# One matmul per sample in a column tile, for the feature products of a recommendation tower

## The diff under test

Each sample's 27 x 27 products are now a matmul of their own, with 32 weight columns and 27 moving columns, placed in one of four column tiles of the array by the sample's place in its group. Its result goes to the 32 partitions of that column tile. A segment's results lie side by side in one bank, 216 columns over all 128 partitions, and ScalarE copies them with one instruction. The five zero columns per sample are now written too, so the two clears of `diag` by VectorE and their semaphore go.

```diff
-OWN = (GS - 1) * W + SLOTS
...
             def read_products(t, s):
                 act.wait_ge(prod_full, SEGS * t + s + 1)
-                if s == 0 and t < 2:
-                    act.wait_ge(diag_ready, t + 1)
-                elif s == 0:
+                if s == 0 and t >= 2:
                     act.wait_ge(table_made, t - 1)
-                for i in range(GS):
-                    last = nc.scalar.activation(
-                        diag[t % 2][W * i:W * i + SLOTS, s * SEG_GROUPS * SLOTS:(s + 1) * SEG_GROUPS * SLOTS],
-                        prod_part(prod[s % 2], i), ACT.Copy)
-                last.then_inc(prod_read, 1)
+                nc.scalar.activation(diag[t % 2][:, s * SEG_GROUPS * SLOTS:(s + 1) * SEG_GROUPS * SLOTS],
+                                     prod[s % 2][:, 0:SEG_GROUPS * SLOTS], ACT.Copy).then_inc(prod_read, 1)
...
-            nc.vector.memset(diag[0][:, :], 0.0).then_inc(diag_ready, 1)
...
-            nc.vector.memset(diag[1][:, :], 0.0).then_inc(diag_ready, 1)
...
                 for g in range(SEG_GROUPS):
-                    at = t % FEAT_TILES * FT + (s * SEG_GROUPS + g) * P
-                    own = feats[:, at:at + OWN]
-                    group = feats[:, at:at + P]
-                    to = (g // BANK_GROUPS) * BANK + (g % BANK_GROUPS) * GS * SLOTS
-                    last = nc.tensor.matmul(prod[s % 2][0:OWN, to:to + GS * SLOTS], own,
-                                            group.rearrange("d (s w) -> d s w", w=W)[:, :, 0:SLOTS],
-                                            start=True, stop=True)
+                    for i in range(GS):
+                        at = t % FEAT_TILES * FT + ((s * SEG_GROUPS + g) * GS + i) * W
+                        last = nc.tensor.matmul(prod[s % 2][i * W:(i + 1) * W, g * SLOTS:(g + 1) * SLOTS],
+                                                feats[:, at:at + W], feats[:, at:at + SLOTS],
+                                                start=True, stop=True, tile_position=(0, i * W))
                 last.then_inc(prod_full, 1)
```

More of the change, by code:

```diff
@@ L166, in tower_program @@
         one_made = sem("one_made")
-        diag_ready = sem("diag_ready")
         picks_ready = sem("picks_ready")
@@ L700, in _ @@
             last.then_inc(l3_full, 1)
-def prod_part(buf, i):
-    return buf[W * i:W * i + SLOTS, :].rearrange("p (k r) -> p k r", k=SEG_BANKS)[:, :, 0:BANK_GROUPS * GS * SLOTS]\
-        .rearrange("p k (g r) -> p k g r", g=BANK_GROUPS)[:, :, :, i * SLOTS:(i + 1) * SLOTS]
 def kernel(**inputs):
```

## What the kernel has to compute

```python
e = jnp.stack([tbl_0[ids[:, 0]], ..., tbl_25[ids[:, 25]]], axis=1)
combined = jnp.concatenate((dense[:, None, :], e), axis=1)          # 2048 x 27 x 128
interactions = jnp.einsum('bfd,bgd->bfg', combined, combined)
iu, ju = jnp.triu_indices(27, k=1)
z = jnp.concatenate((dense, interactions[:, iu, ju]), axis=1)
h = jnp.concatenate([z, dense], axis=1)                             # 2048 x 607
h = jnp.maximum(h @ W_top1 + b_top1, 0.0)                           # 512
h = jnp.maximum(h @ W_top2 + b_top2, 0.0)                           # 256
y = h @ W_top3
```

## Baseline

| | |
|---|---|
| time, median of 3 runs | 399.65 us (399.64 to 399.71) |
| profiled execution: its own time | 398.92 us |
| profiled execution: span | 397.1 us |
| TensorE matmuls (PE) busy | 386.0 us, 97% |
| TensorE weight loads (PEld) busy | 374.3 us, 94% |
| GpSimd (POOL) busy | 277.6 us, 70% |
| VectorE (DVE) busy | 244.0 us, 61% |
| ScalarE (ACT) busy | 225.7 us, 57% |
| granted TensorE clock, mean of the span | 1.00 (2.4 GHz) |

### One profiled run, no edit

The page is one execution under the profiler, slowest core; times in us unless marked ns, Lnnn a source line. Parts: engine busy times, 40 slices in busy tenths (PEclk is TensorE's granted clock), DMA queues, the critical chain, the costliest instruction groups (busy, mean ns, idle before and its releaser), DMA issues.

```text
span 397.1 us, 8493 instructions
## 1 busy us (share of the span) xinstructions
PE 386.0 (97%) x3276; PEld 374.3 (94%) x3276; DVE 244.0 (61%) x684; ACT 225.7 (57%) x473; POOL 277.6 (70%) x296
## 2 busy tenths in 40 slices
PE   8998888999999999999999999999999999999998
PEld 7887878999999999999999999999999999999896
DVE  7899867373765838465583847558385746813421
ACT  3485757454663755466375546647564664747462
POOL 5777877777777777777777777777777777777000
PEclk9999999999999999999999999999999999999999
DMA  8998233333332323334333333323333222222000
GB/s 183 254 279 224 65 92 79 71 86 79 76 92 72 78 67 86 80 75 93 74 82 68 87 79 77 91 70 80 73 83 86 55 55 59 55 55 53 9 2 0
DMA packets 24596, 33.98 MB, mean 86 GB/s; under 512 B 8590, under 2 KB 18342, under 8 KB 24557
## 3 DMA queue, kind: packets, MB, share of 16 engines
q0 software_dynamic: 9216, 18.89, 19.7%
q1 hardware_dynamic: 13260, 14.41, 14.8%
q10 hardware_dynamic: 2080, 0.15, 0.5%
HBM read 33.41 MB, written 0.01 MB: 84 GB/s over the span
## 4 chain that ended last, share of the span: by engine, by line
PE 75%; POOL 16%; issue 5%; ACT 2%; DMA 2%; DVE 0%
PE side L558 23%; PE prod L588 22%; POOL rows L299 16%; PE mlp L606 10%; PE side L569 6%; PE mlp L617 6%; PE mlp L608 3%; PE mlp L625 2%; PE mlp L598 1%; DMA rows<-in_tbl,ids 1%; ACT diag L344 1%; PE prod L685 1%; ACT feats L327 1%; DMA ids<-in_gather_ids 1%; PE side L692 1%
## 5 line engine op out<-in xcount | busy, mean ns | idle before, releaser
L299 POOL DMA_INDIRECT rows<-in_tbl,ids x288 | 276.7, 961 | 89.2 <-issue 86.3
L441 DVE TENSOR_SCALAR onehot<-wanted,row_no 125x256 fp32r<-125x256 int32 (+1 forms) x528 | 163.5, 381 | 15.8 <-PE side L558 13.2
L344 ACT ACTIVATE diag<-prod 27x216 f32<-27x216 f32 x256 | 87.7, 342 | 134.0 <-PE prod L588 131.7
L558 PE MATMUL side<-onehot,table_hi 125*128 125x256 f32 x496 | 126.3, 293 | 1.7 <-DVE onehot L441 1.2
L558 PE MATMUL side<-onehot,table_lo 125*128 125x256 f32 x496 | 121.3, 283 | 0.0
L588 PE MATMUL prod<-feats 128*123 128x108 f32 x1024 | 119.7, 270 | 1.5 <-ACT feats L327 1.5
L588 PEld LDWEIGHTS prod<-feats 128*123 128x123 f32 x1024 | 115.3, 188 | 2.1 <-ACT feats L327 1.9
L469 DVE TENSOR_SCALAR h<-mlp,b_sb 128x128 f32<-128x128 f32 x86 | 24.9, 344 | 119.9 <-PE mlp L608 75.4
L558 PEld LDWEIGHTS side<-onehot,table_hi 125*128 125x128 f32 x496 | 94.6, 191 | 2.4 <-issue 2.4
L558 PEld LDWEIGHTS side<-onehot,table_lo 125*128 125x128 f32 x496 | 94.8, 191 | 0.0
L327 ACT ACTIVATE feats<-side 128x512 f32<-128x512 f32 (+1 forms) x80 | 78.6, 1022 | 1.2
(11 more groups left out here) (53 smaller groups left out, 130.4 us busy)
## 6 DMA issues: line engine op xcount, KB each, us to landing
wanted<-in_small_ids SPq DMA_DIRECT2D x56, 128.0 KB, 3.3
rows<-in_tbl,ids POOLq DMA_INDIRECT x288
feats<-in_tbl SPq DMA_DIRECT2D x7, 448.0 KB
dense<-in_dense_rows SPq DMA_DIRECT2D x16, 64.0 KB
w_sb<-in_w_pairs SPq DMA_DIRECT2D x1, 702.0 KB
table<-in_tbl SPq DMA_DIRECT2D x1, 560.0 KB
w_sb<-in_w SPq DMA_DIRECT2D x1, 512.0 KB
feats<-in_tbl SPq DMA_DIRECT2D x7, 52.0 KB
```

What stands on the lines that cost most here:

```text
L299: gp.indirect_dma_start(rows[:, q % SLOTS_OF_ROWS, f * D:(f + 1) * D], None, large_tables[g + f], bass.IndirectOffsetOnAxis(ap=ids[:, t, g ...
L344: last = nc.scalar.activation(diag[t % 2][W * i:W * i + SLOTS, s * SEG_GROUPS * SLOTS:(s + 1) * SEG_GROUPS * SLOTS], prod_part(prod[s % 2] ...
L441: made = nc.vector.tensor_scalar(onehot[v % 2][:, c - row_nos_at(h), :], wants, row_no[:, c:c + 1], None, ALU.is_equal)
L558: last = nc.tensor.matmul(look_bank(v)[:, 0:BS], part_of(part, k)[:, c * D:(c + 1) * D], onehot[v % 2][:, c, :], start=(c == 0 and part is ...
```

## Timing with the edit

The kernel now needs 1.6% less time.

| | before | after |
|---|---|---|
| time, median of 8 runs each | 399.63 us (398.92 to 399.71) | 392.9 us (392.0 to 394.02) |
| ratio, with its 95% interval | | 0.9839 (0.9825 to 0.9854) |
| profiled execution: own time, span | 398.92, 397.1 us | 393.36, 391.5 us |
| TensorE matmuls busy | 386.0 us, 97% | 346.5 us, 89% |
| ScalarE busy | 225.7 us | 167.9 us |

What follows compares the result with a forecast made beforehand. TensorE was taken to set the pace only just ahead of GpSimd's gathers, so savings count mainly in the tail: sooner turn, single copy and shorter last segments sum to about -5.5 us, giving 394 us, range 390 to 417.

Steps and rivals of the forecast that it cites:

- A quicker TensorE soon meets the gathers: Between 92 and 199 us: gathers need 22.4 us a tile, TensorE about 23.0, so most mid-kernel savings cannot reach the end.
- A slower TensorE is paid in full: Between 92 and 199 us TensorE sets the pace, busy for all 107 us, so any added TensorE time counts fully.
- A segment gets shorter only if the column tiles overlap; one after another an instruction costs 28 ns: Products' segments: 64 instructions break even at 27 ns each; serial ones cost 28 ns, no gain; overlap somewhat likelier than not.
- The estimate of 0.9 us: Products on TensorE: a segment's forecast time if loads and matmuls in different column tiles overlap, against 1.71 us before.
- The last rows are turned about 1 us sooner: In the tail: the turn of the last rows was forecast to come about 1 us earlier.
- One copy instead of four gives about 1 us on the chain: In the tail, at 371 us: four copies of 0.34 us per segment become one, saving about 1 us.
- The last tile's segments shrink by 3 to 4 us: In the tail: the last tile's four segments, together 7.3 us, were forecast to shrink by 3 to 4 us.
- The other side named in the prediction: TensorE-bound stretch: serial column tiles, 32 ns an instruction, 2.05 us a segment, add 16 us, about 415 us; slower: chance 0.43.

## Afterwards

### Why the prediction was right

The measured 392.9 us lie 1.1 us below the forecast of 394 us. The main cause: a segment of products takes 0.7 to 0.9 us of TensorE instead of 1.71 us because four column tiles work at the same time, and of the 39.5 us of TensorE's busy time that this saves only 6.7 us reach the end, because GpSimd's gathers, one every 1.25 us, ran without a break already before the change and hold the pace of the middle. The last gather ends at 367.5 us with the change and 367.6 us without; the span behind it fell from 29.5 to 24.0 us.

- **A quicker TensorE soon meets the gathers.** Right. With the change GpSimd and its issue time are 91% of the chain that ended last, and with 14 gathers left out the changed kernel took 376.15 us, 16.8 us less, against 14 x 1.25 = 17.5 us if each gather counted in full.
- **A slower TensorE is paid in full.** Right, as far as one run shows it. With the products' loops in the other order a segment took 0.13 us more than before the change, which 64 times makes 8.3 us; the kernel became 9.2 us longer, and its last gather ended at 367.0 us all the same.
- **A segment gets shorter only if the column tiles overlap; one after another an instruction costs 28 ns.** Right, and now shown. With the same instructions ordered so that eight samples in a row used one column tile, a segment took 1.84 us, 28.7 ns an instruction, and the kernel 408.59 us, slower than before. With the tiles alternating it is 11 to 15 ns (0.69 to 0.94 us a segment). The estimate of 0.9 us was at the long end of that. The 28 ns came from the weight load (32 of 123 columns of 107 ns); the 28.7 ns fit it, but no run changed the loads alone.

  The Trainium skill, "TensorE: Matmul & The Clock Gate", section "Back-to-back issue gap", gives about 25 ns as a floor for matmuls of 1 to 64 columns. With one tile at a time the trace is in line with it (28.7 ns); over alternating tiles it is not (11 to 15 ns), and the measurement decides. The Trainium skill, same page, "Part 3: Packing small matmuls — row/col tiling", says that a weight load overlaps matmuls under way only if the row group differs. Here all row groups are the same, and 64 loads of 109 ns each, with their matmuls between them, lie within 0.65 us, so the trace differs and decides.
- **The last rows are turned about 1 us sooner.** Right in kind, too small: they were turned from 368.66 us on instead of 371.04 us, 2.4 us sooner. The prediction counted little for the middle; but TensorE stood behind the gathers when these ended, and that backlog is gone. It can be worked off once only: the change in the first 14 tiles alone took 395.8 us and in the last two alone 393.62 us, and the two gains add up to more than the whole gain.
- **One copy instead of four gives about 1 us on the chain.** Too large, and not resolved in the time: with four copies put back the kernel took 393.26 us, which the intervals don't tell from the change (0.9854 and 0.9839, each with about 0.0015 to either side). The copies ahead of the last features did shrink from 1.40 to 0.35 us. But from the last rows' turn to the last tile's products the kernel took 3.2 us before, 2.6 us with the change and 3.1 us with four copies put back: what remains hides behind the turn and the second layer's matmuls of 1.8 us.
- **The last tile's segments shrink by 3 to 4 us.** Nearly: from the start of its products to the first layer behind them were 8.2 us (374.20 to 382.36 us) and are 5.3 us (371.26 to 376.57 us), 2.9 us less. The segments themselves shrank by more, from 7.1 to 3.0 us, but 1.54 us of that went into a new wait, TensorE for VectorE's pair table.

The terms came out as 2.4, 0.6 and 2.9 us, where 1, 1 and 3 to 4 us had been forecast. The sum is 5.9 us against 5.5 us; that it fits so well is partly luck, since the errors were of opposite sign. The other side named in the prediction, column tiles one after another at 32 ns an instruction and about 415 us, is what the products with the loops in the other order ran into, at 28.7 ns and 408.59 us.

### What to carry to other kernels

In this kernel small matmuls in column tiles paid only when neighbouring instructions went to different tiles: with the loops in the other order the same instructions made it 2.4% slower, not 1.6% faster. Before a saving is summed over a loop, divide a stretch by the instructions that the second busiest engine issues in it: GpSimd here stood at 70% busy, but with its 0.30 us of issue per gather it was full, and 22.4 us a tile against TensorE's 23.0 us left almost nothing to win. What an engine saves under such a pace is paid once, as its backlog when the pacing work ends, and then in the part behind it.

### What the runs showed of the hardware

Float32 loads of 32 weight columns for four different column tiles overlap: 109 ns from start to end each, and one starts about every 10 ns (64 within 0.65 us). With 16 in a row in one tile an instruction starts every 28.7 ns on average, most neighbours 31 or 32 ns apart. Alternating the four tiles thus gave a factor of 2.0 to 2.7 (1.84 us against 0.94 and 0.69 us), not four; what sets the last 10 ns, and whether two alternating tiles would do as well, was not tried.

An engine that waits more can lose its clock: while TensorE stood still for 3.15 us from 353.8 us on, its granted clock fell to 0.50 (1.2 GHz), where it stayed until about 366 us, and six matmuls of the first layer took 1.28 us instead of 0.67 us. In this kernel it cost nothing that the time shows (392.9 us, and 393.36 us with the clock kept up): with the clock at 1.00 in the same stretches TensorE waited 1.45 us for the last rows, which it did not do at the low clock.
